# Score masks from ScalarE, and a new order of VectorE's and TensorE's work, in an early-fusion transformer block

## The chip, the cores and the metric

One core of a Trainium2 chip runs the whole program in one launch. The metric is device time in microseconds (us). The kernel before takes 364.49 us, the median of 3 runs (364.02 to 365.88).

## What is computed

Sixteen images of 96x96x3 are cut into 36 patches each, normalised, projected to 256 numbers, normalised again and joined with a class token and 77 text rows of 256: 114 tokens an image, 1824 in all, in fp32. Then comes one causal attention layer and one layer of experts:

```python
h = concatenate([tokenise(x), txt], axis=1)              # (16, 114, 256)
h = h + attention(layernorm(h))                          # 16 heads of 16, upper triangle masked
n = layernorm(h)
e = argmax(softmax(n @ gate_w))                          # one of 8 experts for each token
h = h + p[e] * (gelu(n @ w1[e] + b1[e]) @ w2[e] + b2[e]) # 256 -> 1024 -> 256, p the router's share
```

## The kernel before

Each engine has a program of its own, written out by hand, and they meet at semaphores. The engines are PE (TensorE), DVE (VectorE), ACT (ScalarE), POOL (GpSimd) and SP (which issues most DMAs). There are three stages.

**Start.** Images are loaded, normalised by DVE, transposed by PE, and multiplied with the patch weights into six tiles (`patch_mm`, L849). DVE adds the bias and normalises each tile (`tile_stats`, L1232; `tile_rows`, L1244), and SP places the rows (`place_tile`, L422). PE also transposes the attention weights (`weight_T`) and the bias b1 of the experts (L903). From L976 PE makes the first image's transposed rows (`norm_T`), puts the causal mask into three banks (`mask`), multiplies queries and keys (`project_qk`), then puts in the fourth mask and transposes the second image's rows. SP issues the loads of all w2 (8 of 1 MB, L439) when the rows are placed and `wT_copied` is 5.

**Attention.** `attention_steps` (L369) walks over 17 steps; step s works on the scores of image f = s, on the projections of n = s + 1, the transposes of m = s + 2, the output projection of b = s - 1 and the router's logits of r = s - 2. Steps 4 to 11 are in a hardware loop of two steps a turn, the others are written out. A step's 16 heads are four groups of four, each with a PSUM bank (2 to 5). In a bank stands the causal mask first (0 or -1e30); the scores are added onto it. The mask of groups 0 and 1 is a bf16 matmul of PE (`mask`, L930, L932), that of groups 2 and 3 (`OWN_MASKS = 2`, L73) a copy by ACT from SBUF (`write_mask`, L680). For a step, in this order:
- PE (L987): scores (L1018), transposes for r (L965), queries and keys of n (L920), output projection of b (L1037), logits (L972), transposes of the probabilities of group 0, value product of n (L926), transposes of groups 1 to 3 (L993), transposes for m (L912), two masks, sums of the probabilities (L1075), probabilities times values (L1082).
- DVE (L1504): reciprocal of the sums (L1529), largest score of groups 0 and 1 (L1512), scaling of b (L1538), then `largest(2)`, `subtract_largest(1)`, `largest(3)`, `subtract_largest(2)`, `subtract_largest(3)` (L1519), residual of b (L1575) and its statistics, odd keys (L1501), copy of group 2's transposed probabilities (L1601), normalised rows of b (L1496).
- ACT (L731): x2T copy (L718), exponentials of group 0 straight from the bank, four with the largest as bias (`exponentiate_scores`, L742, L747), query copy, exponentials of groups 1 to 3 in place (L753) between the copies of transposed groups 0, 1 and 3 (L738), then two masks (L681), even keys (L694), values (L703), xnT (L677). The masks wait for all four transposed groups to have been copied (`pT2_copied`, `pT_copied`).

The scores of the next step wait for the even keys and for the masks (`k_copied`, `masked`, L1009 to L1014).

**Routing and experts.** In step 15 (`routing`, also the last with scores) DVE works out, between its score work, the experts of the first 4 blocks of 128 slots, and the slots of 13 images' tokens up to `tag` (L1452). PE then keeps itself busy with 10 matmuls that nobody reads (`keep_awake`, L833, L836), multiplies the tags (`tell`, L956, L958), and in step 16 DVE reads out which token rows each block holds (`read_tokens`, L1456, L1463). POOL gathers these rows from DRAM (`load_block`, L572, L576). `keep_experts` (L1390) lets SP load w1 of a block's expert (1 MB, L448). A block is transposed (`block_T`), multiplied with w1 (`hidden`, L1100, L1111), goes through Gelu on ACT, and is multiplied with w2, at first plainly (`down_whole`, L1132, blocks 0 and 1), then in three products of split operands (`down`, L1116, L1124). The split is DVE's (`split_act`, L1646, L1650 and L1652; `lower_w2`, L1655, L1658), with ACT's upper part of w2 (L792); both wait for `y_ps`, the end of the product before. `copy_block` (L1632, L1636) copies the transposed block, `finish_block` (L1661) adds the residual; its `blk_done` lets POOL gather the block three further on. From block 4 a hardware loop runs turns of `hidden(k + 1)`, `block_T(k + 2)`, `down(k)`. The order of the first blocks is written out (PE L1150 to L1187, DVE L1684 to L1764).

## Time and profile before

| what | us |
|---|---|
| median of 3 runs | 364.49 (364.02 to 365.88) |
| the profiled execution | 365.54 |
| its span, first to last instruction | 363.8 |
| busy in the span: PE, DVE, ACT, POOL | 338.1 (93%), 286.6 (79%), 212.2 (58%), 108.1 (30%) |
| mean granted clock of TensorE | 0.987 |

The attention steps run from about 42 to 197 us, the experts from about 199 us. An instruction is named by its line in the kernel, the tile that it writes and those that it reads; tiles that share a room carry the room's name (`w_ring` is the probabilities, `bank` any PSUM bank, `work` the small operands, `rows_room` the gathered blocks). What a row shows in square brackets is the idle time of the engine just before it, and who ended it.

### The profile page before, as it was taken

How to read it: one execution, taken by the hardware profiler on the slowest of the kernel's cores; microseconds unless marked ns; L12 is line 12 of the kernel's file. 1: busy time of each engine (PE TensorE's matmuls, PEld its weight loads, DVE VectorE, ACT ScalarE, POOL GpSimd, SP SyncE). 2: the span in 40 equal slices, each digit the busy share in tenths (PEclk: the TensorE clock that was granted, in tenths of full speed). 3: DMA queues.
4: the chain of work that ended last, by engine and by line, in shares of the span. 5: the costliest groups of instructions: out<-in, count | busy, mean ns of one | idle time of the engine just before them, and what ended most of it. 6: DMA issues, size and time to landing. Idle time of an engine off the chain costs nothing.

```text
span 363.8 us, 9763 instructions
## 1 busy us (share of the span) xinstructions
PE 338.1 (93%) x3329; PEld 299.7 (82%) x3329; DVE 286.6 (79%) x583; ACT 212.2 (58%) x533; POOL 108.1 (30%) x192
## 2 busy tenths in 40 slices
PE   4799999999999999999978999799999999999991
PEld 2477777888888888888855989799999999999991
DVE  1886879999898989988997466868878878877870
ACT  1553377777676777777752455447657656566540
POOL 5452522222222222220003213205233234243231
PEclk9999999999999999999998999999999999999998
DMA  7462089910000000000018796727466575562000
GB/s 191 155 220 87 25 271 349 328 57 28 28 26 26 23 25 18 25 26 29 13 35 308 264 388 199 269 87 245 161 242 220 169 254 199 183 245 85 30 2 0
DMA packets 24350, 50.35 MB, mean 138 GB/s; under 512 B 2130, under 2 KB 14587, under 8 KB 24195
## 3 DMA queue, kind: packets, MB, share of 16 engines
q1 hardware_dynamic: 20699, 41.56, 34.3%
q0 software_dynamic: 2816, 7.64, 6.3%
q10 hardware_dynamic: 808, 0.79, 0.7%
q8 instruction: 16, 0.26, 0.3%
q14 instruction: 11, 0.09, 0.1%
HBM read 43.78 MB, written 6.62 MB: 139 GB/s over the span
## 4 chain that ended last, share of the span: by engine, by line
PE 78%; DVE 7%; DMA 4%; ACT 4%; issue 3%; POOL 1%; DVEq 0%; SPq 0%; POOLq 0%; ACTq 0%
PE bank L1111 18%; PE bank L1124 14%; PE bank L920 7%; PE bank L993 6%; PE bank L857 4%; PE bank L1018 4%; PE bank L1075 4%; PE bank L926 3%; PE bank L1082 3%; PE bank L1037 3%; DMA rows_room<-token_rows,from_row 2%; DMA experts<-in_x_dram 2%; ACT w_ring L738 2%; PE bank L1138 2%; PE bank L1096 1%
## 5 line engine op out<-in xcount | busy, mean ns | idle before, releaser
L1111 PE MATMUL bank<-blkT,w_ring 128*128 128x128 f32 x704 | 82.7, 275 | 0.0
L1111 PEld LDWEIGHTS bank<-blkT,w_ring 128*128 128x128 f32 x704 | 80.7, 192 | 0.1
L792 ACT ACTIVATE w_up<-experts 128x1024 fp32r x38 | 38.1, 1053 | 40.2 <-PE bank L1124 40.2
L802 ACT ACTIVATE rows_room<-bank,b1T 128x128 f32<-128x128 f32 x176 | 49.7, 365 | 15.3 <-PE bank L1111 14.7
L576 POOL DMA_INDIRECT rows_room<-token_rows,from_row x22 | 22.9, 1040 | 97.9 <-DVE blk_out L1673 92.3
L1124 PE MATMUL bank<-w_up,act_up 128*128 128x256 f32 x152 | 45.2, 298 | 1.9 <-DVE w_low L1658 1.9
L1658 DVE TENSOR_TENSOR w_low<-experts,w_up 128x1024 fp32r<-128x1024 f32 x38 | 44.7, 1217 | 0.0
L1124 PE MATMUL bank<-w_up,act_low 128*128 128x256 f32 x152 | 43.7, 287 | 0.0
L1124 PE MATMUL bank<-w_low,act_up 128*128 128x256 f32 x152 | 43.4, 286 | 0.0
L1512 DVE TENSOR_REDUCE smax<-bank 114x4 f32<-114x456 f32 x64 | 38.5, 624 | 2.5 <-PE bank L1018 0.9
L519 POOL TENSOR_TENSOR rs<-mv,eps 114x1 f32<-114x1 f32 (+1 forms) x31 | 6.0, 195 | 109.7 <-DVE mv L1594 89.6
L993 PE MATMUL bank<-ident,w_ring 114*114 114x114 f32 x256 | 32.1, 266 | 1.6 <-ACT w_ring L753 1.5
L753 ACT ACTIVATE w_ring<-w_ring 114x456 f32<-114x456 f32 x48 | 27.7, 580 | 8.6 <-DVE w_ring L1519 8.2
L1529 DVE RECIPROCAL work<-bank 128x228 f32<-128x228 f32 x16 | 25.3, 1581 | 8.6 <-PE bank L1075 8.6
L584 POOL DMA_INDIRECT out_dram<-blk_out,to_row x22 | 26.3, 1194 | 18.3 <-DVE blk_out L1673 12.8
L993 PEld LDWEIGHTS bank<-ident,w_ring 114*114 114x114 f32 x256 | 27.1, 138 | 5.3 <-ACT w_ring L753 2.7
L920 PE MATMUL bank<-work,attn_w 128*128 128x114 f32 x256 | 31.4, 276 | 0.0
L1124 PEld LDWEIGHTS bank<-w_up,act_up 128*128 128x128 f32 x152 | 29.4, 193 | 2.1 <-issue 2.1
L1650 DVE CAST act_up<-rows_room 128x1024 fp32r<-128x1024 f32 x19 | 13.6, 715 | 21.8 <-PE bank L1124 20.7
L920 PEld LDWEIGHTS bank<-work,attn_w 128*128 128x128 f32 x256 | 29.9, 192 | 0.7 <-ACT work L677 0.4
L1124 PEld LDWEIGHTS bank<-w_low,act_up 128*128 128x128 f32 x152 | 29.5, 194 | 0.0
L1124 PEld LDWEIGHTS bank<-w_up,act_low 128*128 128x128 f32 x152 | 29.3, 193 | 0.0
(182 smaller groups left out, 637.1 us busy)
## 6 DMA issues: line engine op xcount, KB each, us to landing
w_ring<-in_L_ffn_w_dram SPq DMA_DIRECT2D x22, 1024.0 KB, 5.2
experts<-in_L_ffn_w_dram SPq DMA_DIRECT2D x8, 1024.0 KB, 12.6
token_rows<-work SPq DMA_DIRECT2D x16, 228.0 KB
experts<-in_x_dram SPq DMA_DIRECT2D x3, 576.0 KB, 6.7
rows_room<-in_txt_dram SPq DMA_DIRECT2D x1, 1232.0 KB
attn_w<-in_L_ffn_b_dram SPq DMA_DIRECT2D x1, 1024.0 KB, 9.4
experts<-in_L_tok_W_proj_dram ACTq DMA_DIRECT2D x2, 384.0 KB, 5.7
experts<-in_L_attn_w_attn_dram SPq DMA_DIRECT2D x1, 768.0 KB, 4.8
```

The source lines that it names most:

```text
L576: pool.indirect_dma_start(out=blk_in[:, k % RING, :], out_offset=None, in_=token_rows[0:known * T, :], in_offset=bass.IndirectOffsetOnAxis ...
L584: pool.indirect_dma_start(out=out_rows, out_offset=bass.IndirectOffsetOnAxis(ap=to_row[:, k:k + 1].bitcast(U32), axis=0), in_=blk_out[:, k ...
L753: act.activation(probs[:, g, :, :], probs[:, g, :, :], ACT.Exp).then_inc(exp_done, 1)
L792: act.activation(w2_up[:, part, :], w2_sb[:, bass.ds(e, 1), part, :], ACT.Copy)\
L802: ins = act.activation(actT[:, par, c, :], bank[2 * par + c // 4][:, c % 4 * 128:(c % 4 + 1) * 128], ACT.Gelu, bias=b1T[:, bass.ds(e * FC ...
L920: ins = pe.matmul(A[:, m * T:(m + 1) * T], w_attnT[:, k, m * 128:(m + 1) * 128], xnT[:, par, k, :], start=(k == 0), stop=(k == EC - 1))
L993: ins = pe.matmul(bank[2 + g][0:T, i * T:(i + 1) * T], probs[:, g, i, :], ident[0:T, 0:T], start=(i == 0), stop=(i == HG - 1), is_transpos ...
L1111: ins = pe.matmul(bank[2 * par + n][:, j * 128:(j + 1) * 128], w1_now[:, slot, c, f * 128:(f + 1) * 128], blkT[:, par, c, :], start=(c == ...
L1124: ins = pe.matmul(bank[4 + par][:, 0:E], a[:, c, :], w[:, c, :], start=(c == 0 and n == 0), stop=(c == FC - 1 and n == 2))
L1512: dve.tensor_reduce(smax[:, g, :], bank[2 + g][0:T, 0:HG * T].rearrange("p (h t) -> p h t", h=HG), AX.X, ALU.max, negate=(g == 0)).then_in ...
L1529: dve.reciprocal(rsum, OX[:, EC * T:2 * EC * T]).then_inc(rsum_done, 1)
L1658: dve.tensor_tensor(w2_low[:, part, :], w2_sb[:, bass.ds(e, 1), part, :], w2_up[:, part, :].bitcast(F32), ALU.subtract).then_inc(w2_split, 1)
```

## The change

ACT writes the masks of groups 1 to 3 and PE that of group 0 alone. PE has the transposes of groups 1 and 2 and those for m ahead of the fourth group's, and the value product behind them. DVE subtracts group 2's largest before it looks for group 3's. In step 15 all four groups go through the exponentials with bias, so DVE subtracts nothing there, and its slot work up to `tag` comes ahead of the statistics of b; `keep_awake` runs 5 matmuls in place of 10. At the start the last patch product is halved around `norm_T(0, 0)`, the first queries and keys come ahead of the masks, b1's transposes and copy come later, and `tile_rows(5)` moves into step 0. Among the experts the first half of `hidden(2)` comes ahead of the second `tell`, and DVE has `copy_block(4)` behind the weights' pieces and the split of block 3 ahead of `finish_block(2)`. The diff, with four spaces of indent less:

```diff
@@ -70,7 +70,7 @@
 PAIRS = 4
-OWN_MASKS = 2
+OWN_MASKS = 3
 HALF = B // 2
@@ -660,8 +660,6 @@
             keep_wT(g)
-        act.wait_ge(wT_ps, 5)
-        act.activation(b1T[:, :], bank[6][:, 0:X * FC], ACT.Copy).then_inc(wT_copied, 1)
         act.wait_ge(v_ones, 1)
@@ -709,6 +707,8 @@
         copy_xnT(1, 1)
+        act.wait_ge(wT_ps, 5)
+        act.activation(b1T[:, :], bank[6][:, 0:X * FC], ACT.Copy).then_inc(wT_copied, 1)
         copy_v(0, 0)
@@ -739,13 +739,13 @@

-            def exponentiate_scores():
-                act.wait_ge(max_done, NG * f + 1)
+            def exponentiate_scores(g):
+                act.wait_ge(max_done, NG * f + g + 1)
                 if not early(f, 1):
-                    act.wait_ge(pT_ps, NG * (f - 1) + 1)
+                    act.wait_ge(pT_ps, NG * (f - 1) + g + 1)
                 for h in range(HG):
-                    ins = act.activation(probs[:, 0, h, :], bank[2][0:T, h * T:(h + 1) * T], ACT.Exp,
-                                         bias=smax[:, 0, h:h + 1])
+                    ins = act.activation(probs[:, g, h, :], bank[2 + g][0:T, h * T:(h + 1) * T], ACT.Exp,
+                                         bias=smax[:, g, h:h + 1])
                 ins.then_inc(exp_done, 1)
@@ -757,17 +757,23 @@
                 keep_ranks()
-            if f is not None:
-                exponentiate_scores()
-                if n is not None:
-                    copy_q(n)
+            if f is not None and n is None:
+                exponentiate_scores(0)
+                exponentiate_scores(1)
+                copy_pT(0)
+                exponentiate_scores(2)
+                copy_pT(1)
+                exponentiate_scores(3)
+                copy_pT(2, pT2_copied)
+                copy_pT(3)
+            elif f is not None:
+                exponentiate_scores(0)
+                copy_q(n)
                 exponentiate(1)
...
                 copy_pT(1)
-                if n is None:
-                    copy_pT(2, pT2_copied)
                 copy_pT(3)
@@ -898,11 +904,7 @@
         weight_T(3)
-        pe.wait_ge(wT_copied, 3)
-        pe.wait_ge(ld_const, 32)
-        pe.transpose(bank[6][:, 0:X * FC], b1_nat[:, :], ident[0:X * FC, 0:X * FC]).then_inc(wT_ps, 1)
-        patch_mm(5)
-        pe.wait_ge(wT_copied, 5)
+        patch_mm(5, range(0, PC // 2))

@@ -974,14 +976,18 @@
         norm_T(0, 0)
+        patch_mm(5, range(PC // 2, PC))
+        pe.wait_ge(wT_copied, 4)
+        project_qk(0, 0)
         for g in range(NG - 1):
...
             mask(g)
-        project_qk(0, 0)
+        norm_T(1, 1)
+        pe.wait_ge(ld_const, 32)
+        pe.transpose(bank[6][:, 0:X * FC], b1_nat[:, :], ident[0:X * FC, 0:X * FC]).then_inc(wT_ps, 1)
         pe.wait_ge(pz_biased, TILES)
         mask(NG - 1)
-        norm_T(1, 1)
         pe.wait_ge(v_ones, 1)
@@ -1022,6 +1028,7 @@
                 pe.wait_ge(xnT_copied, 2)
+                pe.wait_ge(wT_copied, 5)
                 project_v(0, 0)
@@ -1041,17 +1048,19 @@
                 probs_T(0)
+            if f is not None:
+                probs_T(1)
+                probs_T(2)
             if n is not None:
...
                 pe.wait_ge(xnT_copied, n + 1)
-                project_v(n, 1 - par)
-            if f is not None:
-                probs_T(1)
-                probs_T(2)
-                probs_T(3)
             if m is not None:
                 norm_T(m, par)
+            if f is not None:
+                probs_T(3)
+            if n is not None:
+                project_v(n, 1 - par)
             if f is not None:
@@ -1066,7 +1075,7 @@
                     pe.wait_ge(ranks_kept, 2)
-                    keep_awake(10, A)
+                    keep_awake(5, A)
                     pe.wait_ge(tokens_tagged, 1)
@@ -1167,9 +1176,10 @@
         down_whole(0, 0, e, 1)
+        hidden(2, 2, [0])
         pe.wait_ge(tokens_tagged, 2)
         tell(OX[:, TELLS:TELLS + 2 * LATE], tagged2, B, 0, 2).then_inc(tokens_ps, 1)
-        hidden(2, 2)
+        hidden(2, 2, [1])
         block_T(3, 3)
@@ -1310,7 +1320,6 @@
         tile_stats(TILES - 1)
-        tile_rows(TILES - 1)

@@ -1510,7 +1519,7 @@
                 dve.tensor_reduce(smax[:, g, :], bank[2 + g][0:T, 0:HG * T].rearrange("p (h t) -> p h t", h=HG),
-                                  AX.X, ALU.max, negate=(g == 0)).then_inc(max_done, 1)
+                                  AX.X, ALU.max, negate=(g == 0 or n is None)).then_inc(max_done, 1)

@@ -1541,26 +1550,25 @@
                     largest(1)
+                    tile_rows(TILES - 1)
                 if routing:
                     compare_counts()
-                largest(2)
-                if routing:
+                    largest(2)
                     sum_full()
-                subtract_largest(1)
-                if routing:
                     end_full()
-                largest(3)
-                if routing:
+                    largest(3)
                     cap_full()
-                subtract_largest(2)
-                if routing:
                     compare_blocks(EARLY, early_end[0:1, 1:])
                     early_slots()
-                subtract_largest(3)
-                if routing:
                     count_ends(EARLY)
...
                     keep_experts(0, EARLY)
+                else:
+                    largest(2)
+                    subtract_largest(1)
+                    subtract_largest(2)
+                    largest(3)
+                    subtract_largest(3)
             if choosing:
@@ -1579,16 +1587,24 @@
                     rest_of_weight(first_part, 0)
+                if routing:
+                    keep_logits(r)
+                    own_slots(FIRST)
+                    sum_slots(FIRST)
+                    whole_slots(FIRST)
+                    part_slots(FIRST)
+                    cast_slots(FIRST)
+                    find_blocks(in_blk1, FIRST, 0, EARLY)
+                    find_slots(0, FIRST)
+                    tag(tagged1, in_blk1, 0, 2).then_inc(tokens_tagged, 1)
                 dve.wait_ge(resid_done, b + 1)
...
                     shift_logits(0, FIRST)
-                if routing:
-                    own_slots(FIRST)
                 if ending:
...
                 dve.wait_ge(ln2_chain, b + 1)
-            if r is not None and not choosing:
+            if r is not None and not choosing and not routing:
                 keep_logits(r)
@@ -1610,14 +1626,6 @@
                 choose(0, FIRST)
-            if routing:
-                sum_slots(FIRST)
-                whole_slots(FIRST)
-                part_slots(FIRST)
-                cast_slots(FIRST)
-                find_blocks(in_blk1, FIRST, 0, EARLY)
-                find_slots(0, FIRST)
-                tag(tagged1, in_blk1, 0, 2).then_inc(tokens_tagged, 1)
             if ending:
@@ -1741,7 +1749,6 @@
         finish_block(1, 1, expert_of((0, 1), first))
-        copy_block(4, 0)
         dve.wait_ge(l_exp, 2)
@@ -1749,6 +1756,10 @@
         tag(tagged2, in_blk2, 2, 2 + PIECES).then_inc(weights_tagged, 1)
+        copy_block(4, 0)
+        split_act(3, 1)
+        for half in range(2):
+            lower_w2(3, half, expert_of((0, 3), first))
         late_blocks = slice(EARLY, NBLK)
@@ -1756,9 +1767,6 @@
         finish_block(2, 2, expert_of((0, 2), first))
-        split_act(3, 1)
-        for half in range(2):
-            lower_w2(3, half, expert_of((0, 3), first))
         dve.wait_ge(weights_ps, 2)
```

## Rows read from the trace of the kernel before

**Rows 1.** the page, chain that ended last: shares of the span by engine
```profile
PE 78%; DVE 7%; DMA 4%; ACT 4%; issue 3%; POOL 1%; DVEq 0%; SPq 0%; POOLq 0%; ACTq 0%
```

**Rows 2.** the chain that ended last: start us, us, what; three attention steps
```profile
133.33 0.98 PE bank L1075 x16
...
152.10 0.98 PE bank L1075 x16
...
161.36 0.98 PE bank L1075 x16
...
163.13 0.97 PE bank L1018 x16
...
170.13 0.39 PE bank L932 x2
...
170.62 0.98 PE bank L1075 x16
```

**Rows 3.** timeline of the step from 161.36, ScalarE and VectorE
```profile
161.35 1.03 ACT L681 ACTIVATE bank<-mask_f 114x456 f32<-114x456 f32 x2
...
162.32 0.43 ACT L694 ACTIVATE work<-bank,in_pair 128x228 f32<-128x228 f32 x1
...
164.12 1.17 DVE L1512 TENSOR_REDUCE smax<-bank 114x4 f32<-114x456 f32 x2
...
169.19 0.17 DVE L1594 BATCH_NORM_AGGREGATE mv<-six 114x2 f32<-114x6 f32 x1
...
169.62 0.62 DVE L1601 COPY w_ring<-bank 114x456 f32<-114x456 f32 x1
...
170.30 0.41 DVE L1496 TENSOR_SCALAR work<-work,mv,rs 114x256 f32<-114x256 f32 x1
```

**Rows 4.** timeline from the last patch product to the first queries and keys
```profile
35.04 2.83 PE L857 MATMUL bank<-experts 128*96 128x256 f32 x12
...
38.60 2.04 PE L920 MATMUL bank<-work,attn_w 128*128 128x114 f32 x16
```

**Rows 5.** timeline of the last attention step and the one behind it
```profile
184.00 1.10 ACT L747 ACTIVATE w_ring<-bank,smax 114x114 f32<-114x114 f32 x4
...
189.67 3.41 PE L836 MATMUL bank<-mask_bf,ident_bf 114*114 114x456 bf16 x10 [0.76 <-ACT w_ring L738]
...
192.13 0.26 DVE L1452 TENSOR_TENSOR tag_room<-in_blk,tags 114x104 bf16<-114x104 bf16 x1
...
193.84 0.17 DVE L1463 TENSOR_SCALAR from_row<-token_of 128x4 int32<-128x4 f32 x1
```

**Rows 6.** timeline of the first expert blocks
```profile
213.35 0.57 PE L958 MATMUL bank<-tag_room,in_slot 114*128 114x36 bf16 x16 [0.56 <-DVE tag_room L1452]
...
226.52 0.42 DVE L1636 COPY blkT<-bank 128x256 f32<-128x256 f32 x1 [1.95 <-PE bank L1096]
...
227.76 3.73 PE L1111 MATMUL bank<-blkT,w_ring 128*128 128x128 f32 x32
...
230.80 0.68 DVE L1650 CAST act_up<-rows_room 128x1024 fp32r<-128x1024 f32 x1
231.15 1.18 POOL L576 DMA_INDIRECT rows_room<-token_rows,from_row  x1 [4.02 <-DVE blk_out L1673]
...
234.04 0.36 PE L1124 MATMUL bank<-w_up,act_up 128*128 128x256 f32 x1 [1.89 <-DVE w_low L1658]
```

**Rows 7.** stretches of the span: busy us of each engine, PEclk, DMA share, GB/s
```profile
190.60:192.60 2.00, 2.00 (x7) 1.18 (x6) 2.00 (x3) 0.00 (x0) 0.00 (x0) 0.50 0.82 313
...
234.70:238.00 3.30, 3.30 (x18) 3.30 (x17) 0.88 (x3) 0.00 (x0) 0.00 (x0) 0.50 0.69 277
```

**Rows 8.** the chain that ended last, around two down products
```profile
234.04 4.62 PE bank L1124 x24
...
242.44 2.88 PE bank L1124 x24
```

**Rows 9.** the gathers of line 576, issue to landing
```profile
DMA to landing us min/median/max: 3.4/3.8/6.6
```


## The prediction, made before the changed kernel ran

> **What bounds the kernel now.** I read the page's chain by engine first: TensorE holds 78% of what sets the end [rows 1], so an edit counts if it takes work or a wait off TensorE. Then the chain in order of time, to see what closes a step of attention. A step written out lasts 9.26 us (161.36 to 170.62) and one in the loop 9.39 (133.33 to 152.10 is two) [rows 2]. TensorE runs through it nearly without a pause: the two masks end at 170.52, and 0.10 later the sums begin. Next the timeline of the same step on VectorE and ScalarE, to see how far behind they are: VectorE's copy of group 2's transposes ends at 170.24 (169.62 + 0.62), 0.38 before TensorE's sums, and ScalarE ends the even keys at 162.75 (162.32 + 0.43), 0.38 before the scores at 163.13 [rows 2, 3]. So TensorE leads, and both others follow at less than 0.4 us. Last I read the places where TensorE stands: 0.56 us for the tags before the second `tell`, and 1.89 before `down(3)` [rows 6]. The chain shows the price behind the second: 24 matmuls take 4.62 us where they take 2.88 later [rows 8], and in 234.7 to 238.0 the granted clock is 0.50, the lower of the two levels, 1.2 GHz [rows 7].
>
> **The change, part by part,** against the profiled execution's 365.54 us.
>
> *The start.* Now the last patch product ends at 37.87, and queries and keys begin at 38.60 [rows 4]: 0.73 for two transposes, masks and ScalarE's copy. With the product cut in half around the transposes, the copy lies beside the second half, and the masks come later. What is left is some 0.2 for the transposes, so 0.5 earlier. `tile_rows(5)`, one VectorE operation, moves into step 0 behind the two largest and pushes the rest there by its length; one DVE operation of such a size is 0.4 to 0.6 (the 0.41 and 0.62 of [rows 3]), but only its part beyond VectorE's own lead counts. SP's placing of tile 5 and the eight w2 loads behind it go out 1 to 2 us later; their first reader stands at the experts, behind all of attention, so nothing. I take -0.4, between -0.8 and 0.
>
> *The steps, 14 from scores to scores.* On TensorE one of two masks goes, 0.20 of the 0.39, and the 0.10 wait, because the fourth transposes now have the value product between them and the sums: 9.26 becomes 8.96 [rows 2]. But ScalarE's masks wait for VectorE's copy, and the next scores for ScalarE. This circle is: scores to first largest 0.99 (163.13 to 164.12); first largest to the end of the copy 6.12 (to 170.24); two masks and even keys 1.40 (161.35 to 162.75) [rows 2, 3]. A third mask adds half of the 0.97 between the masks' start and the keys', 0.49. Group 3's largest and its subtraction now stand next to each other and can't overlap as neighbours do (the two in the row of 1.17 overlap by some 0.07): about 0.1. Two handovers, VectorE to ScalarE and ScalarE to TensorE, are not shown alone; each is between 0.03 and 0.15, and I take the 0.10 with which TensorE follows ScalarE's copy. The circle is 0.99 + 6.12 + 0.1 + 1.40 + 0.49 + 0.2 = 9.30 against 9.26. So the circle of three engines takes over from TensorE and eats the whole 0.30. I take +0.05 a step, 14 steps, +0.7. The bounds are TensorE alone, -0.30 a step (-4.2 in all), and the mask and the 0.1 added in full, +0.59 (+8.3). Both are far: TensorE's bound asks that the others keep clear, where VectorE is busy from 164.12 to the copy's end; the upper asks that ScalarE was late already, where it had 0.38 to spare. The likely band is -0.1 to +0.2 a step. The other order of group 2's subtraction only brings its exponentials forward by a largest, and nobody waits for them longer than before.
>
> *The last step with scores.* VectorE loses three subtractions (some 0.55 each as neighbours), and the slot work comes ahead of the statistics, so the tags end at about 190.9, not 192.39 [rows 5]. ScalarE pays: a group is now 1.10 us, not the length of a 0.6 operation, three times 0.5 more, partly in waits that it had; its last copy ends some 0.6 later than the 189.6 at which the filler begins. Five filler matmuls cost 1.7 (half of 3.41) and fewer cover less, but the `tell` is still done by 192.9. Then the statistics, GpSimd's square root and the normalised rows stand ahead of `read_tokens`: some 0.4 for the statistics (an operation of the norm's length), 0.17 for the aggregate, 0.94 from its end to the norm's start (169.36 to 170.30), 0.41 [rows 3]: 190.9 + 1.9 = 192.8, and from there some 0.6 for three small operations of 0.17: token rows at 193.4, not 194.01 [rows 5]. The gather follows these, and the first block the gather. I take -0.6, between -1.5 and +0.3.
>
> *The first half of `hidden(2)` ahead of the `tell`.* The wait of 0.56 [rows 6] is filled by matmuls that are ready. VectorE's `read_tokens` and `finish_block(0)` come 1.2 later, and so does the gather of block 4, which has two blocks of lead. I take -0.6.
>
> *Block 3's split.* Now `act_up` of block 3 starts at 230.80, though the product that it waits for ends where `hidden(4)` begins, at 227.76; its chain to the first matmul is 3.24 (230.80 to 234.04) [rows 6]. Ahead of the finish it starts at 227.9 or so and is ready at 231.2, before TensorE has done `hidden(4)` (227.76 + 3.73 = 231.49), the second weights `tell` and a transpose. The whole 1.89 goes. `copy_block(4)` is now behind the weights' pieces; these, `finish_block(2)` and the rows fill the 3.9 between 226.94 and 230.80, and TensorE's wait for the copy would begin at 227.76: with VectorE free from about 224.6 the pieces end by 227.1, and the copy (0.42) just fits. With the gap goes, I think, the fall of the clock right behind it: 4.62 - 2.88 = 1.74 [rows 8]. Together -3.6; the gap alone would be -1.9. What is late next: `finish_block(2)` comes 2.3 behind where it would be, and with it block 6's gather, issued at 231.15 today [rows 6] for a transpose at 242. A gather lands 3.4 to 6.6 after issue, 3.8 in the middle [rows 9]. It would be issued near 233.4 against a need at 237.7: +0.2, between 0 and 1.5.
>
> Behind this the loop of turns is TensorE's alone, and keeps what it gets. Sum: -0.4 + 0.7 - 0.6 - 0.6 - 3.6 + 0.2 = -4.3, so 365.54 becomes 361.2. The profiled execution is 1.05 above the median, and the three runs spread over 1.86, about the 1.74 of one fall of the clock: the quicker ones may not have had it. Then the gain on the median is smaller than 4.3, but the changed kernel's time is the same 361.2, and I keep that, 3.3 below 364.49.
>
> The rows show that clock level behind a gap, and within the filler too: 0.50 in 190.6 to 192.6 [rows 7], with matmuls back to back. The Trainium skill, "TensorE: Matmul & The Clock Gate", Part 1 (The HAM clock gate), says that the half rate is the default which activity lifts, and that the instant of the change differs from run to run. By it this change's five missing filler matmuls speak against it: TensorE has less activity before the first blocks, and a 1.74 saved in one place can come back in another, 362.9.
>
> **The rivals.** (a) ScalarE becomes late: all three masks stand between VectorE's copy and the scores, with the handovers at their upper end. For it: only 0.38 to spare where a mask is 0.49. Against: VectorE's copy was 0.38 early. At +0.2 a step it is +2.8 in place of +0.7: 363.3, no change. (b) The same mechanism in full, +0.59 a step: 361.2 - 0.7 + 8.3 = 368.8, slower. It decides from the point at which a step costs more than 5.0/14 = 0.36 on this frame (the other terms being -5.0). (c) TensorE keeps half of its 0.30 a step: -0.1 to -0.2, 361.2 - 0.7 - 2.1 = 358.4. (d) The gap is filled but not the fall of the clock, or block 6's gather is 1.5 late, which opens the gap again: 362.7 to 362.9. That the masks do not leave TensorE is not possible: the matmuls are gone from its program.
>
> **How the numbers follow.** Forecast 0.60, at 361.2, its own range 359.8 to 362.6; (a) 0.12; (b) 0.04; (c) 0.13; (d) 0.11. A measurement of this kernel tells about 0.5% (1.8 us) from no change: faster is below 362.67. That takes nearly all of the forecast, (c), and a third of (d): 0.76. The same: most of (a) and (d), and the forecast's edge, 0.18. Slower: (b) and an edge of (a), 0.06. The range takes in (c) and (a): 358.2 to 363.6.
>
> **What would show it.** In the profile after: one L932 a step, with the sums right behind it; three L681; the scores' TensorE row showing a wait for ScalarE's keys (the circle) or none (c); step length 9.2 to 9.5; `from_row` about 0.6 earlier against the last scores; no wait of TensorE for `w_low` of block 3, granted clock 1.00 there. I am wrong if steps are shorter than 9.1 or longer than 9.6, or if 24 matmuls still take over 4 us near 235.

## The result, and the profile after

The changed kernel takes 364.20 us (median of 20 runs, 363.07 to 366.80). The kernel before, run beside it, takes 366.45 (20 runs, 363.96 to 368.55; the three shown ahead of the prediction are among its quicker ones). The ratio is 0.9944, 95% interval 0.9926 to 0.9963: faster by 0.6%. I had said 361.2, in 358.2 to 363.6: the direction held, the size did not, and the measured time lies outside the range.

The profiled execution after takes 363.18 us (span 361.4) against 365.54 (363.8), so 2.36 less where I had 4.3. Each part is read from the same row in both traces (the token rows at the end of their row, all others at the start):

| part | forecast | measured | from what |
|---|---|---|---|
| start | -0.4 | -0.55 | first scores 41.87 to 41.32 |
| attention, first to last scores | +0.7 | +2.68 | 139.71 to 142.39 us |
| last step with scores | -0.6 | -0.62 | last scores to token rows, 12.43 to 11.81 |
| token rows to first `hidden` | 0 | +0.06 | 6.63 to 6.69 |
| half of `hidden(2)`, block 3's split, clock | -4.2 | -4.36 | first `hidden` to `hidden(5)`, 37.85 to 33.49 |
| late gathers, rest | +0.2 | +0.43 | `hidden(5)` to the last `down_whole`, 114.26 to 114.69 |
| sum | -4.3 | -2.36 | |

So one term is far off: the steps. They are 15, not the 14 of my sum, and this is where their 2.68 arises (start of scores to start of scores):

| steps | before | after | difference |
|---|---|---|---|
| 0 | 9.15 | 9.49 | +0.34 |
| 1, 2, 12, 13 (written out) | 9.25 to 9.26 | 9.32 to 9.33 | +0.27 together |
| 3 | 9.26 | 9.63 | +0.37 |
| 4 to 11 (hardware loop) | 9.376 mean | 9.547 mean | +1.37 together |
| 14 | 9.26 | 9.59 | +0.33 |

The page's chain by engine after, which answers [rows 1]:

```profile
PE 59%; DVE 13%; DMA 7%; SPq 6%; issue 5%; ACT 4%; POOL 2%; DVEq 1%; ACTq 0%; POOLq 0%
```

TensorE's 78% has become 59%, but this can't be read as time that TensorE stood still: it is busy 93% of the span as before. The chain takes another way. From 47.17 to about 75 us it now goes through SP's queue and a store of token rows, and from 235.98 to 246.3 through VectorE's split and a gather. In the steps from 80 to 182 us VectorE's largest and subtractions hold 24% of it (`smax` 13.7, `w_ring` 10.6). The timeline of a written-out step after, which answers [rows 3] (start us, us, engine, line, operation; TensorE, then VectorE, then ScalarE):

```profile
155.47 1.04 PE L1024 MATMUL bank<-work 32*114 32x228 f32 x16
...
161.50 0.60 PE L999 MATMUL bank<-ident,w_ring 114*114 114x114 f32 x4 [0.27 <-ACT w_ring L753]
161.94 1.03 PE L928 MATMUL bank<-attn_w,work 128*114 128x256 f32 x4
162.81 0.36 PE L934 MATMUL bank<-mask_bf,ident_bf 114*114 114x456 bf16 x1
163.09 0.99 PE L1084 MATMUL bank<-w_ring,ones_pair 114*32 114x228 f32 x16
...
164.80 0.66 PE L1024 MATMUL bank<-work 32*114 32x228 f32 x8
...
162.16 0.62 DVE L1617 COPY w_ring<-bank 114x456 f32<-114x456 f32 x1
...
162.82 1.50 ACT L679 ACTIVATE bank<-mask_f 114x456 f32<-114x456 f32 x3
164.26 0.43 ACT L692 ACTIVATE work<-bank,in_pair 128x228 f32<-128x228 f32 x1
```

Two chains close it within 0.1 us of each other. The circle of the prediction is there: VectorE's copy ends at 162.78, three masks start 0.04 later, the even keys end at 164.69, and 0.11 later come the scores: 9.33, where I had worked out 9.30. And TensorE stands before the fourth transposes for group 3's exponential (161.50); from there on its own work reaches the scores at 9.33 too, since the value product that used to stand ahead of these transposes is now behind them.

The loop is another matter. Its last step in the kernel after, and then the same step before, in the same view:

```profile
146.00 1.04 PE L1024 MATMUL bank<-work 32*114 32x228 f32 x16
...
153.33 0.36 PE L934 MATMUL bank<-mask_bf,ident_bf 114*114 114x456 bf16 x1
153.77 0.98 PE L1084 MATMUL bank<-w_ring,ones_pair 114*32 114x228 f32 x16
...
155.47 0.46 PE L1024 MATMUL bank<-work 32*114 32x228 f32 x4
...
152.80 0.62 DVE L1617 COPY w_ring<-bank 114x456 f32<-114x456 f32 x1
```

```profile
144.45 1.04 PE L1018 MATMUL bank<-work 32*114 32x228 f32 x16
...
152.10 0.98 PE L1075 MATMUL bank<-w_ring,ones_pair 114*32 114x228 f32 x16 [0.20 <-ACT w_ring L738]
153.80 0.46 PE L1018 MATMUL bank<-work 32*114 32x228 f32 x4
...
151.13 0.62 DVE L1601 COPY w_ring<-bank 114x456 f32<-114x456 f32 x1
...
151.36 0.55 ACT L738 ACTIVATE w_ring<-bank 114x456 f32<-114x456 f32 x1 [0.25 <-PE bank L993]
```

In both, the sums start 0.35 us after VectorE's copy of group 2 ends (153.42 to 153.77; 151.75 to 152.10), and 1.70 after the sums' start come the scores. (In the other loop steps after, this last distance is 1.75 within a turn, where the scores start 0.19 behind ScalarE's keys, and 1.81 to 1.83 from one turn of the loop to the next.) The copy ends 7.42 after the scores' start where it was 7.30. The row of before names ScalarE (ended 151.91) as releaser; the runs below show that this was not what held the sums in the loop.

The experts' part took about the time forecast. The timeline and the windows after, which answer the second half of [rows 6] and [rows 7, 8]:

```profile
228.86 0.69 DVE L1658 CAST act_up<-rows_room 128x1024 fp32r<-128x1024 f32 x1 [1.08 <-PE bank L1133]
...
228.59 3.73 PE L1120 MATMUL bank<-blkT,w_ring 128*128 128x128 f32 x32
...
232.74 0.37 PE L1133 MATMUL bank<-w_up,act_up 128*128 128x256 f32 x1
```

```profile
234.00:238.00 4.00, 4.00 (x37) 4.00 (x36) 3.11 (x7) 1.70 (x2) 2.37 (x2) 1.00 0.81 308
...
192.00:196.00 4.00, 3.53 (x34) 2.20 (x38) 2.45 (x8) 0.37 (x1) 0.74 (x2) 0.57 0.99 378
```

Block 3's split starts at 228.86, right behind the product it waits for, TensorE has no wait before `down(3)` at 232.74, and the granted clock in 234 to 238 is 1.00, where it was 0.50 in 234.7 to 238.0 [rows 7]. In this pair of executions the five filler matmuls fewer left the low clock of the last step as it was (0.57 in 192 to 196 after, 0.57 in 190 to 194 before), and the way from the token rows to the first `hidden` grew by 0.06. That does not settle the rival that I had hung on the clock. From the last scores to the first `hidden` the profiled execution of the change took 18.50 us and that of before 19.06; but in the fifteen profiled executions of kernels with the changed code in this stretch it took 18.10 (g1) to 20.27 us (e2), with a mean granted clock from 1.00 (e3, e6) to 0.75 (e2), and in the five with the old code 19.06 to 20.05. Among those with a mean clock of 0.91 there it is 18.10 to 18.56 against 19.06 to 19.20. What was late next was a gather, but not the one that I had named: `block_T(6)`, at 239.28, waits for nothing, and the gathers of blocks 7 and 9 are late (start us, us, what, in the chain after):

```profile
242.16 4.17 DMA rows_room<-token_rows,from_row
...
255.52 4.65 DMA rows_room<-token_rows,from_row
```

### The profile page after: what moved, and what is told of

It is laid out like the page before. It is cut to its first block, busy times and chain, and to the rows that moved or that the text cites. A ratio compares the mean times of both kernels' runs of the same rounds, so it can differ in the third digit from the quotient of the medians.

```text
span 361.4 us, 9731 instructions
## 1 busy us (share of the span) xinstructions
PE 335.6 (93%) x3309; PEld 295.3 (82%) x3309; DVE 286.8 (79%) x580; ACT 223.5 (62%) x557; POOL 110.7 (31%) x192
## 4 chain that ended last, share of the span: by engine, by line
PE 59%; DVE 13%; DMA 7%; SPq 6%; issue 5%; ACT 4%; POOL 2%; DVEq 1%; ACTq 0%; POOLq 0%
PE bank L1120 16%; PE bank L1133 13%; SPq L440 5%; DVE smax L1521 4%; PE bank L1024 4%; DMA rows_room<-token_rows,from_row 4%; PE bank L1084 3%; DVE w_ring L1528 3%; PE bank L1147 3%; PE bank L863 3%; PE bank L928 3%; PE bank L842 3%; PE bank L999 2%; PE bank L1091 2%; DMA token_rows<-work 2%
## 5 line engine op out<-in xcount | busy, mean ns | idle before, releaser
L999 PEld LDWEIGHTS bank<-ident,w_ring 114*114 114x114 f32 x256 | 25.9, 139 | 11.2 <-ACT w_ring L753 7.8
L584 POOL DMA_INDIRECT out_dram<-blk_out,to_row x22 | 28.4, 1290 | 18.3 <-DVE blk_out L1681 12.8
L738 ACT ACTIVATE w_ring<-bank 114x456 f32<-114x456 f32 x49 | 26.8, 547 | 5.0 <-PE bank L999 4.1
L1133 PEld LDWEIGHTS bank<-w_up,act_up 128*128 128x128 f32 x152 | 28.6, 188 | 0.0
L1133 PEld LDWEIGHTS bank<-w_up,act_low 128*128 128x128 f32 x152 | 28.5, 187 | 0.0
```

The lines of the kernel that those rows point to most:

```text
L584: pool.indirect_dma_start(out=out_rows, out_offset=bass.IndirectOffsetOnAxis(ap=to_row[:, k:k + 1].bitcast(U32), axis=0), in_=blk_out[:, k ...
L738: act.activation(probsT[:, g, :, :, :], bank[2 + g][0:T, 0:HG * T].rearrange("p (c v t) -> p c v t", c=EC, v=2), ACT.Copy).then_inc(copied, 1)
L999: ins = pe.matmul(bank[2 + g][0:T, i * T:(i + 1) * T], probs[:, g, i, :], ident[0:T, 0:T], start=(i == 0), stop=(i == HG - 1), is_transpos ...
L1133: ins = pe.matmul(bank[4 + par][:, 0:E], a[:, c, :], w[:, c, :], start=(c == 0 and n == 0), stop=(c == FC - 1 and n == 2))
```

## The experiments

In all of them "written out" is a plain step outside the loop and "loop" the mean of steps 4 to 11, read from the timeline; the time is the median of 4 to 10 runs, beside the kernel before on the same chip (365.7 to 366.0 each time). Steps are read from one execution each; the same step in kernels with the same code differs by 0.01 to 0.02 as a rule. Theory letters are those of the expectations.

### Parts of the new order undone

```diff
# e1: the value product back between the transposes of groups 0 and 1
# e2
-    OWN_MASKS = 3
+    OWN_MASKS = 2
# e3: tile_rows(TILES - 1) back ahead of step 0
# e4: the value product's first pass ahead of the fourth transposes
+                    project_v(n, 1 - par, [0])
                 if f is not None:
                     probs_T(3)
                 if n is not None:
-                    project_v(n, 1 - par)
+                    project_v(n, 1 - par, [1])
# e5
                         largest(2)
                         subtract_largest(1)
-                        subtract_largest(2)
                         largest(3)
+                        subtract_largest(2)
                         subtract_largest(3)
```

> The changed kernel with TensorE's value product back between the first and the second group's transposes, three masks still ScalarE's. Theory (the new TensorE order uncovers group 3's exponential): TensorE no longer stands 0.25 to 0.4 us before the fourth transposes; steps written out fall from 9.33 to about 9.26, those in the loop from 9.57 to about 9.4, the time by 1.5 to 2 us. But the copy of the fourth transposes is then uncovered, and three masks follow it. Rival (the third mask on ScalarE closes the circle): steps stay at 9.3 written out and 9.5 or more in the loop, and TensorE's scores wait for ScalarE's keys; the time is the same within 0.5 us, or up to 1 us longer.

Measured 365.01 us; written out 9.46 to 9.48 (step 1 9.26), loop 9.552, and the scores start 0.10 behind ScalarE's keys. So the theory missed, and the rival holds but for the written-out steps, which grow by 0.15.

> The changed kernel with ScalarE writing two masks and TensorE two, its new order kept. Theory (TensorE's wait for group 3's exponential sets the step): a mask of 0.2 us comes back onto TensorE behind the value product, where nothing covers it, so steps grow by up to 0.2: 9.5 written out, 9.6 to 9.7 in the loop, the time +1 to +3 us. Rival (ScalarE's third mask sets the step): steps fall to 9.1 to 9.3 and the time by 2 to 3 us.

Measured 364.56; written out 9.51, loop 9.568. Written out the mask given back to TensorE costs 0.19, as by the theory; in the loop it costs 0.02, which neither had.

> The changed kernel with the last tile's rows made ahead of attention again. Theory (that VectorE operation in step 0 and the token-row stores queued behind the later w2 loads cost something): step 0 falls from 9.49 to about 9.3, the wait of VectorE for the token-row store near 75 us goes, the step around it falls from 9.63 to 9.5; the time falls by 0.3 to 0.5 us. Rival (both are covered): no step moves by more than 0.05, the time is the same.

Measured 363.24; step 3 is 9.36 (9.63 in the change), step 0 9.46 (9.49), loop 9.546; first to last scores 142.06 against 142.39. So the rows in step 0 cost 0.3 us, nearly all of it three steps later. The median is 0.96 lower; the steps explain a third of this.

> The changed kernel with the value product in two halves, one ahead of the fourth group's transposes and one behind. Theory (TensorE idles before the fourth transposes while ScalarE does group 3's exponential): the half fills the wait, which goes to under 0.1; steps fall by 0.1 to 0.3 until the next bound, VectorE's copy of group 2 with the three masks behind it, written out 9.2 to 9.3, in the loop about 9.45; the time falls by 1 to 3 us. Rival (the circle through VectorE and the masks binds already): the wait goes but comes back as a wait before the sums or the scores, and steps and time stay within 0.05 and 0.5 us.

Measured 364.40; written out 9.25 to 9.32, loop 9.536: the loop and the time stay, as by the rival. Two rows of a written-out step of e4 are of use further down:

```profile
171.64 0.62 DVE L1620 COPY w_ring<-bank 114x456 f32<-114x456 f32 x1
...
172.31 0.98 PE L1087 MATMUL bank<-w_ring,ones_pair 114*32 114x228 f32 x16
```

Here too VectorE's copy is the last that the sums wait for (ScalarE's had ended at 172.16), and they start 0.05 behind it, not 0.35.

> The changed kernel with one edit: VectorE looks for group 3's largest before it subtracts group 2's again, as before. Theory V (in the hardware loop VectorE's order sets the step: the third subtraction stands right behind its largest, and the copy of group 2's transposes ends 0.12 us later): loop steps fall from 9.547 to about 9.42 (mean), 8 steps of them, -1.0 us; written-out steps fall by at most 0.05. Time 363.2 against 364.2 of the changed kernel. Theory S (the order of ScalarE's masks and TensorE's late fourth transposes set the step, whatever VectorE does): loop steps stay within 0.03 of 9.547 and the time at 364.2.

Measured 366.35 (ratio 1.0022, 1.0000 to 1.0043), written out 9.57, loop 9.647: both theories missed. TensorE and ScalarE in a written-out step of e5:

```profile
161.29 0.97 PE L999 MATMUL bank<-ident,w_ring 114*114 114x114 f32 x8
162.43 0.60 PE L999 MATMUL bank<-ident,w_ring 114*114 114x114 f32 x4 [0.17 <-ACT w_ring L753]
...
161.79 0.58 ACT L753 ACTIVATE w_ring<-w_ring 114x456 f32<-114x456 f32 x1 [0.50 <-DVE w_ring L1528]
```

With the old order of subtractions group 2's exponential ends at 162.37, TensorE has been ready for these transposes since 162.26, and the fourth transposes start 6.27 after the scores (157.07 to 163.34) instead of 6.03. So VectorE's new order is what TensorE's new order needs; the two can't be judged one by one.

What follows from the five: the loop stays at 9.54 to 9.57 in e1 to e4, whatever TensorE's order and the number of masks. Something common closes it, and e5 shows that it isn't cured by undoing VectorE's order alone. The 0.3 of e3 comes by way of a queue: SP places tile 5's rows, then issues the w2 loads (now from 47.17, before from 45.90), and behind these on the same queue the first stores of the token rows, from 66.27 where it was 64.90 (in e3 65.32). In step 3 VectorE waits for such a store before it may write the residual:

```profile
75.00 0.42 DVE L1583 TENSOR_TENSOR work<-bank,rows_room 114x256 f32<-114x256 f32 x1 [0.18 <-DMA token_rows<-work]
```

### The rest of the change alone

> The changed kernel with its attention steps as before: two masks by TensorE, the value product between the transposes of groups 0 and 1, VectorE's old order of subtractions, tile 5's rows ahead of step 0. The new start, last step and experts stay. If the steps alone hold the loss (2.13 us at the last scores, plus the start's 0.55): loop mean 9.38, written-out steps 9.26, last scores near 181.0 and the time 361.6 (364.2 - 2.7), ratio 0.987 to the kernel before. If the gains of start and experts depend on the new steps: above 363.

Measured 359.69 us (359.12 to 359.76), ratio 0.9829 (0.9794 to 0.9864): written out 9.26, loop 9.38. The change without its new steps is faster than the change by 4.5 us, and by 3.5 in the profiled executions. The steps are 2.55 of these (first to last scores 139.84 against 142.39). 0.35 lies between the last scores and the first `hidden` (18.15 against 18.50; the granted clock there was 1.00), and 0.83 between first `hidden` and last `down_whole`, where this execution has no late gather near 242 and 255. These two I had not expected; both parts differ by more than this between executions of the same code, so they are not shown to be the steps' doing.

> The kernel before with the change's edits among the experts alone: the first half of hidden(2) ahead of the second tell, block 4's copy behind the weights' pieces, block 3's split ahead of finish_block(2). If gap and fall of the clock go together: 366.0 - 3.9 (0.6 for the half, 1.9 for the gap, 1.74 for the clock, 0.35 given back by block 6's gather) = 362.1. If the clock's part hangs on the last step's edits too (five fillers, earlier tags): the gap alone, 366.0 - 2.2 = 363.8, with 24 matmuls near 235 still over 4 us.

```diff
# e7, in the kernel before
+            hidden(2, 2, [0])
             pe.wait_ge(tokens_tagged, 2)
...
-            hidden(2, 2)
+            hidden(2, 2, [1])
...
# and VectorE's order of blocks 2 and 3 as in the change
```

Measured 361.85 us, ratio 0.9891 (0.9853 to 0.9928), as by the first reading: 3.9 us below the kernel before from a few lines moved. The windows and the chain of e7:

```profile
234.00:238.00 4.00, 4.00 (x37) 4.00 (x37) 3.14 (x6) 2.45 (x5) 2.38 (x2) 1.00 0.87 333
```

```profile
232.54 2.88 PE bank L1124 x24
```

24 matmuls take 2.88 where they took 4.62 [rows 8], with the ten fillers still there: gap and fall of the clock go together.

### Group 2's copy, first attempt

> The changed kernel with three ScalarE masks kept, and four edits to its steps: VectorE's old order of subtractions, VectorE's copy of group 2's transposes ahead of its odd keys, the value product's first pass ahead of the fourth transposes and its second behind, tile 5's rows ahead of step 0. Theory V: the copy ends 0.4 us or more earlier, so the circle over VectorE's copy, three masks and the keys opens and steps come to 9.2 (written out) and 9.3 (loop): last scores near 181, time 361.5. Theory S: ScalarE's exponential of group 3 and TensorE's transposes behind it still close the step: steps 9.3 and 9.5, time 363.8.

```diff
# e8: on e3, e4 and e5, VectorE's copy of group 2 changes places with copy_odd_k
+                if f is not None and not routing:
+                    ...
+                       .then_inc(pT2_copied, 1)
                 if n is not None and f is not None:
                     copy_odd_k(n)
```

Measured 366.48, written out 9.61, loop 9.695: missed. Its exponential of group 2 is late as in e5; ScalarE's copy of group 3 ends 7.55 after the scores, and three masks and the keys stand behind it.

### Each part of the new steps alone

> The kernel before with OWN_MASKS = 3 alone: group 1's mask goes from TensorE to ScalarE, all else as it was. Theory C: masks start at 7.55 us after the scores' start, behind the copy of group 3's transposes; three of them and the keys take 1.87, and 0.11 follows: 9.53 a written-out step against 9.26 (the order of subtractions has nothing to do with it), loop 9.6; time 366.0 + 3.5 = 369.5. A theory by which a TensorE mask saved is worth its 0.20 and ScalarE has the room: steps 9.1 to 9.26, time 364 to 366.

```diff
# g3, in the kernel before
-    OWN_MASKS = 2
+    OWN_MASKS = 3
```

Measured 369.13 us, ratio 1.0095 (1.0063 to 1.0126), written out 9.50, loop 9.578. ScalarE and TensorE, written out:

```profile
163.99 1.50 ACT L681 ACTIVATE bank<-mask_f 114x456 f32<-114x456 f32 x3
165.44 0.43 ACT L694 ACTIVATE work<-bank,in_pair 128x228 f32<-128x228 f32 x1
...
165.97 0.85 PE L1018 MATMUL bank<-work 32*114 32x228 f32 x12 [0.19 <-ACT work L694]
```

The scores wait for the keys behind the third mask. This is rival (a): true of the mask alone, +0.24 a step written out and +0.20 in the loop.

> The kernel before with VectorE's new order alone: group 2's largest is subtracted before group 3's is looked for. Group 3's largest and subtraction stand next to each other and don't overlap: 0.12 later on everything behind them. Theory C: TensorE's transposes of group 3, the copies and the sums move with it: at most +0.12 a step, 9.26 to 9.38 written out and 9.38 to 9.50 in the loop, time 366.0 + 1.7 = 367.7. If the 0.12 is hidden, as VectorE's copy ends 0.38 before the sums: steps unchanged, 366.0.

Measured 366.48 against 365.82, ratio 1.0011 (0.9979 to 1.0044). Written out 9.22, loop 9.505: the forecast of +0.12 holds in the loop alone. Elsewhere steps 2, 3, 12 and 13 gain 0.04 and step 1 0.25, and step 14 loses 0.06. The loop of g4, then a written-out step of it, in the same view:

```profile
147.55 0.62 DVE L1512 TENSOR_REDUCE smax<-bank 114x4 f32<-114x456 f32 x1
148.09 1.16 DVE L1519 TENSOR_TENSOR w_ring<-bank,smax 114x456 f32<-114x456 f32 x2
149.17 0.62 DVE L1512 TENSOR_REDUCE smax<-bank 114x4 f32<-114x456 f32 x1
149.82 0.63 DVE L1519 TENSOR_TENSOR w_ring<-bank,smax 114x456 f32<-114x456 f32 x1
...
151.91 0.62 DVE L1603 COPY w_ring<-bank 114x456 f32<-114x456 f32 x1
...
152.88 0.98 PE L1075 MATMUL bank<-w_ring,ones_pair 114*32 114x228 f32 x16 [0.37 <-DVE w_ring L1603]
...
161.27 0.62 DVE L1603 COPY w_ring<-bank 114x456 f32<-114x456 f32 x1
...
161.45 0.55 ACT L738 ACTIVATE w_ring<-bank 114x456 f32<-114x456 f32 x1 [0.23 <-PE bank L993]
...
162.10 0.98 PE L1075 MATMUL bank<-w_ring,ones_pair 114*32 114x228 f32 x16
```

In the loop the sums start 0.35 after VectorE's copy (152.53 to 152.88), and now the row names it. Written out they start 0.10 after ScalarE's copy and 0.21 after VectorE's. In the VectorE rows the last subtraction starts 0.65 after its own largest, where neighbours that don't wait for each other start 0.54 apart (147.55 to 148.09): that is the 0.12 of the forecast. The Trainium skill, "VectorE: DVE Perf Modes", The DRAIN you can't avoid, says of eight copies with a semaphore after each that "the semaphore costs nothing extra here"; this trace, with other operations, differs by 0.11 us for a wait on the operation just before.

### A mask taken out of the circle

> The changed kernel with one edit: ScalarE writes group 1's mask right behind its copy of group 1's transposes, ahead of the copy of group 3's, so that two masks and not three stand behind VectorE's copy. Theory C (steps of the hardware loop are closed by scores, VectorE's copy at 7.43 us, three masks and keys 1.86, handovers 0.2): a mask less there opens that circle by 0.25 to 0.5, loop mean from 9.547 to 9.35 to 9.40, last step before routing from 9.59 to about 9.4; written-out steps stay at 9.32 since TensorE's fourth transposes wait for ScalarE's exponential at 6.03 and 3.30 of its own work follow. Time about 362.3. Theory W (a second closing chain in the loop, VectorE's third subtraction, exponential, fourth transposes, value product, mask, sums): loop stays above 9.50, time 364.

```diff
# g1: group 1's mask right behind the copy of group 1
                     copy_pT(1)
+                    act.wait_ge(pT_copied, 3 * f + 2)
+                    write_mask(1)
                     copy_pT(3)
...
-                    for g in range(NG - OWN_MASKS, NG):
+                    for g in range(2, NG):
```

Measured 363.30; written out 9.32 as said, step 14 9.39 as said, but loop 9.509: theory C is wrong there and W's figure right, though not its chain, as the next run shows.

> The changed kernel with group 1's mask by ScalarE ahead of its copy of group 3's transposes, the value product's first pass ahead of TensorE's fourth transposes, and tile 5's rows ahead of step 0. Theory C: with the first edit the mask circle is open, with the second the exponential of group 3 is covered; TensorE leads again, 9.0 to 9.15 a written-out step and 9.2 to 9.3 in the loop, last scores near 179.5, time 360. If ScalarE's later copy of group 3 holds up the sums instead: 9.3 and 9.45, time 363.

Measured 363.79; written out 9.26, loop 9.511: theory C missed, and W's chain is open here too, as half of the value product stands ahead of the fourth transposes. A loop step of g2:

```profile
153.11 0.98 PE L1089 MATMUL bank<-w_ring,ones_pair 114*32 114x228 f32 x16 [0.51 <-ACT w_ring L738]
...
152.14 0.62 DVE L1622 COPY w_ring<-bank 114x456 f32<-114x456 f32 x1
...
152.27 0.53 ACT L738 ACTIVATE w_ring<-bank 114x456 f32<-114x456 f32 x1
```

TensorE has been ready for half a microsecond, and again the sums start 0.35 after VectorE's copy (152.76 to 153.11). The change, the kernel before, g4 and g2 are four orders with one constant; the loops of e1, e3, e4, g1 and g3 have it too. In e2 and e5 TensorE's own mask ends later than that, and the sums follow it. That made the last theory, D.

### Group 2's copy off the path

> The kernel before with one edit: VectorE's copy of group 2's transposes ahead of its odd keys. Theory D: in the loop the copy ends at 7.0 to 7.1 instead of 7.30, and the next to release the sums is ScalarE's copy of group 3, 7.46 + 0.1: loop 9.376 to 9.28, 0.8 us in all; written-out steps stay at 9.26, where ScalarE's copy sets them already. Time 365.1 against 366.0. Theory L: loop stays at 9.38.

```diff
# h3, in the kernel before: the copy of group 2 ahead of copy_odd_k, as in e8
```

Measured: loop 9.259 in place of 9.376, written out 9.26 as before; first to last scores 138.79 against 139.71. The time, 365.22 against 365.72 (ratio 0.9976, 0.9940 to 1.0012), is too near to tell; the steps are not. The loop of h3:

```profile
151.61 0.99 PE L1075 MATMUL bank<-w_ring,ones_pair 114*32 114x228 f32 x16
...
150.58 0.63 DVE L1599 COPY w_ring<-bank 114x456 f32<-114x456 f32 x1
...
151.01 0.55 ACT L738 ACTIVATE w_ring<-bank 114x456 f32<-114x456 f32 x1 [0.25 <-PE bank L993]
```

With VectorE's copy done at 151.21 the sums start 0.05 behind ScalarE's (151.56). So in the loop of the kernel before VectorE's copy held the sums, though the row names ScalarE. The loop keeps one cost of its own: its steps take 9.20 to 9.24 within a turn, and 9.31 to 9.34 where the next scores stand in the next turn. The kernel before has this as well, 9.33 to 9.35 against 9.42 to 9.46, three times in all.

> The old steps with the new start, last step and experts (359.7 when run), and VectorE's copy of group 2's transposes ahead of its odd keys. Theory D: loop 9.28 in place of 9.38, time 358.9. Theory L: 359.7.

The same edit on e6. Measured 359.27, loop 9.274 (9.38 in e6), written out 9.26.

> The changed kernel with VectorE's copy of group 2's transposes right behind the residual, ahead of the statistics, two masks by ScalarE, the value product's first pass ahead of the fourth transposes, tile 5's rows ahead of step 0. Theory D (in the loop VectorE's copy, ending 7.30 to 7.43 after the scores' start, releases the sums 0.35 later, and 1.70 on come the next scores): the copy now ends near 6.4, nothing of VectorE stands in the step's circle, and TensorE leads: 9.05 written out and 9.1 to 9.2 in the loop, last scores near 178, time 357.5. Theory L (a loop costs its 0.12 to 0.25 whatever the copy does): loop 9.45 or more, time 360.5.

```diff
# h1: on the change with e2, e3 and e4, the copy of group 2 right behind the residual
                     dve.tensor_tensor(res, O[0:T, PROJ:PROJ + E], rows[:, b, :], ALU.add).then_inc(resid_done, 1)
+                    if f is not None and not routing:
+                        ...
+                           .then_inc(pT2_copied, 1)
```

Measured 357.92 (357.60 to 359.25), written out 9.08, loop 9.184. A loop step of it:

```profile
142.68 1.04 PE L1025 MATMUL bank<-work 32*114 32x228 f32 x16
...
149.58 0.55 PE L935 MATMUL bank<-mask_bf,ident_bf 114*114 114x456 bf16 x2
150.06 0.98 PE L1087 MATMUL bank<-w_ring,ones_pair 114*32 114x228 f32 x16
...
148.29 0.63 DVE L1591 COPY w_ring<-bank 114x456 f32<-114x456 f32 x1
```

VectorE's copy ends at 148.92, over a microsecond before the sums, and TensorE goes from its masks into them without a wait: 150.06 is 7.38 behind the scores, where the sums of the change stood at 7.77. h1 differs from the change in four things at once, and no run has them without the early copy; only the copy's effect in the old order (h3) and the third mask's (k1) are isolated.

> As the one with two masks, but ScalarE writes three, group 1's ahead of its copy of group 3's transposes. That copy then ends at 7.46 instead of 7.22 and releases the sums; 1.70 later come the scores: 9.26 written out and 9.3 in the loop by theory D, time 360. If three masks are free once VectorE's copy is early: as with two masks or 0.1 shorter a step, 357.

Measured 361.50 (I had 360), written out 9.26, loop 9.262, the steps as by theory D.

> The two-mask kernel with the copy ahead (9.08 a written-out step, 9.18 in the loop, 357.9 us) and OWN_MASKS = 3 alone, all three masks behind the last copy of transposes. That copy ends at 7.25; three masks and the even keys take 1.87, a handover 0.11: scores at 9.25 to 9.30, written out and in the loop alike. So a third mask by ScalarE costs 0.1 to 0.2 a step where it was to save TensorE's 0.20: last scores near 181, time 360.0. If ScalarE's third mask is free now: 8.9 to 9.05 a step, time 355.

Measured 362.18 (I had 360.0), written out 9.25, loop 9.355, last scores at 181.35. k1 differs from h1 in `OWN_MASKS` alone, so the third mask costs 0.17 a step even now, 2.3 us of the difference at the last scores; 1.0 more lies between the first `hidden` and the last `down_whole` (148.2 us against 147.2), as much as kernels with the same code there differ. TensorE and ScalarE, written out:

```profile
162.84 1.04 PE L1025 MATMUL bank<-work 32*114 32x228 f32 x16 [0.19 <-ACT work L692]
...
162.31 0.43 ACT L692 ACTIVATE work<-bank,in_pair 128x228 f32<-128x228 f32 x1
```

> The same kernel as h1, in more rounds: 357.9 us again, ratio to the kernel before 0.978 to 0.982; written-out steps 9.08, loop 9.18.

Measured 358.20 (357.75 to 359.06), ratio 0.9782 (0.9753 to 0.9811); written out 9.09, loop 9.192. So h1 beats both kernels: 7.8 us below the one before and, by the two ratios, 1.6% below the change.

Masks and orders side by side (time a step, us; the eighth case, TensorE's new order with two masks and VectorE's old order, was not run):

| TensorE's order | ScalarE's masks | VectorE's subtractions | written out | loop |
|---|---|---|---|---|
| old | 2 | old (before) | 9.26 | 9.376 |
| old | 2 | new (g4) | 9.22 | 9.505 |
| old | 3 | old (g3) | 9.50 | 9.578 |
| old | 3 | new (e1) | 9.47 | 9.552 |
| new | 2 | new (e2) | 9.51 | 9.568 |
| new | 3 | new (after) | 9.32 | 9.547 |
| new | 3 | old (e5) | 9.57 | 9.647 |

## Why the prediction was wrong

**What bounds the kernel** (first paragraph): "So TensorE leads, and both others follow at less than 0.4 us." This is the step that failed. I read it in a step written out [rows 2, 3] and carried it to all; more than half of the steps are the loop's. There VectorE's copy already held the sums (h3), so nothing spared on TensorE could gain (giving the mask back to TensorE costs the loop 0.02, e2), and 0.12 added ahead of this copy was paid in full (g4: 9.376 to 9.505). I had seen the 0.13 by which loop steps are longer, and hadn't asked what ends last in them.

**The steps' term**, +0.7: the circle itself was right where I had read it, 9.30 against 9.33 measured. The term measured 2.68. In the loop it was +1.37, or 0.17 a step. Going from the kernel before, 0.13 of it comes with VectorE's order alone (g4), and going from the change 0.04 goes when a mask is taken out from behind the copies (g1, 9.509 against 9.547). The parts don't add up in every order, though: the third mask alone costs the loop 0.20 (g3), and VectorE's old order in the change costs 0.10 more (e5). In steps 0, 3 and 14 it was +1.04; for step 0 I had counted tile 5's rows within the start, and for the others I had no term. Step 14 has the router's numbers on VectorE ahead of the copy, which ends 7.58 after the scores there; most of this is hidden with one mask less behind it (9.39 in g1, 9.59 in the change). Step 3 has the wait for the stored token rows: I priced the w2 loads that go out later as nothing, since their reader is far, but the stores queued behind them are not (e3, 0.27). Step 0 keeps 9.46 without tile 5's rows (e3) and has 9.24 with the old steps (e6), where the kernel before has 9.15. So of its 0.34 some 0.22 belongs to masks and orders, 0.03 to the rows, and 0.09 stays with the old steps: part of what the new start had gained.

**The mask** was to be worth TensorE's 0.20, eaten by the circle. Side by side it saves 0.19 under the new order (9.51 to 9.32), and costs 0.24 under the old (9.26 to 9.50) and 0.17 where the copy is early (9.08 to 9.25). These are written-out steps; in the loop the three are -0.02, +0.20 and +0.17. The sign depends on which chain closes the step, not on the mask.

**The range.** With the steps at 2.68 my frame gives 361.2 + 2.0 = 363.2, which is the profiled time, 363.18. Rival (a) in effect came true: 363.3, with a chance of 0.12, by way of the loop and three special steps rather than by handovers alone. The range ended at 363.6 and the median is 364.20, 1.02 above the profiled execution. That is the frame's other fault: I took the profiled execution of before for a slow one, 1.05 above the median of three runs, and it is 0.91 below the median of twenty (366.45).

**What held:** the start, and the half of `hidden(2)` with block 3's split and the clock, each within 0.2 us; e7 shows the experts' part alone. The last step came out within 0.1 us in this pair of executions, by luck in part: at a like clock the gain up to the first `hidden` lies between 0.5 and 1.1, and whatever the clock, kernels with the same code differ there by up to 2.2. The late gathers cost about what I had set down, but they were those of blocks 7 and 9 and not block 6's. e6 shows that the whole change without its steps brings 6.0 us.

**What stays open:** what fills the 0.35 between VectorE's copy and the sums in the loop. Behind the wait for the copy TensorE's program has up to five more waits against values held in registers, where a written-out step has constants; I did not try them apart, and their number alone can't be the reason: in h3's loop four of them stand behind the wait for ScalarE's copy, and the sums start 0.05 after it. Written out, the same wait for VectorE's copy takes 0.05 (e4). And how often a gather is late: first `hidden` to last `down_whole` took 147.1 to 149.0 us in the profiled executions of kernels with the same experts' code, and the runs don't say what decides it.

## What to carry to other kernels

Find what closes a step in every kind of step there is: in a loop, written out, and in those with something extra, and weigh them by how often they run. Compare the same distance (here the end of a copy to the start of its reader) over several kernels: the one that stays constant names the releaser, where a row with several waits may name another. Work moved off the leading engine gains only what the next two engines leave. So look first for what they do sooner than anyone needs it, and put it behind what others wait for: VectorE's copy ahead of its odd keys alone gained 0.12 a loop step (h3), where the mask alone lost 0.20 to 0.24 (g3).

## What the runs showed of the hardware beyond this

- In the loop the sums start 0.35 us after the end of VectorE's copy that they wait for, in nine kernels of different orders. Written out, the same wait for VectorE's copy takes 0.05 (e4), and one for ScalarE's copy 0.10; in the loop that for ScalarE's takes 0.05 (h3).
- A step whose next scores stand in the next turn of the hardware loop is 0.07 to 0.13 longer than its neighbours within a turn (before: 9.42 to 9.46 against 9.33 to 9.35).
- A VectorE operation that waits for the one just before it starts 0.65 us behind that one's start; one that doesn't, 0.54, both for 114x456 elements.
- The granted clock of the last step differed between profiled executions of kernels that are the same there: 1.00 in 192 to 196 us of e6, 0.57 in the change. With it the stretch from the last scores to the first `hidden` took from 18.10 (g1) to 20.27 us (e2, mean clock 0.75).
- TensorE was the busiest engine by far (93%, VectorE 79%), and yet VectorE's order decided the loop. The Trainium skill, "Perfetto Trace Analysis", Identifying the Most-Contended Engine, says to optimise the most-contended engine first, and for TensorE to judge by the share of the peak that it computes and the busy share of weight loads, not by that of matmuls (weight loads 82% in the kernel before, still above VectorE's 79%). In Optimization Strategy it says to find the gaps on that engine and what blocks it there. Here the first alone misled (a mask less on TensorE). The second pointed the right way, to the gap of 0.20 before the sums in the loop of before; but the row named ScalarE for it, and only moving VectorE's copy showed what held it.
